# One group of value products for both heads of a pair, and query products ahead of the turn in odd steps

## What was changed

The value products of heads 2p and 2p + 1 are made together, at the beginning of step 2p + 2, before that step's turn; before, those of head n closed step n. A group now holds one half (256) of the query rows of both heads in one bank, so that a moving operand has two pieces of 256 or of 128 columns, one of each head. The tile `pT` holds both heads. In odd steps the query products stand ahead of the turn; in even steps the turn stays first of the two. ScalarE, VectorE and the ring follow the same order.

```diff
--- before.py
+++ after.py
@@ -78,12 +78,16 @@
 
     out = []
     b, l = n // HEADS, n % HEADS
-    if 0 <= n < N:
-        out += [(t[0], n) for t in TPARTS]
+
+
+    if n % 2 == 0 and 2 <= n <= N:
+        out += [("av", n // 2 - 1, k) for k in range(2)]
+    turns, queries = [(t[0], n) for t in TPARTS if 0 <= n < N], []
     if 0 <= n + 2 < N:
-        out.append(("q", n + 2))
+        queries.append(("q", n + 2))
         if n % 2 == 0:
-            out.append(("rope", n // 2 + 1))
+            queries.append(("rope", n // 2 + 1))
+    out += queries + turns if n % 2 else turns + queries
     if 0 <= n + 3 < HEADS:
         out.append(("w", n + 3))
     if 0 <= n - 1 < HEADS:
@@ -99,8 +103,6 @@
                 out += [(stage, b - 1, u)] if stage == "xT" else [(stage, b - 1, u, k) for k in range(2)]
         elif 2 <= n < N + 2:
             out.append(("o", n - 2, stage))
-    if 0 <= n < N:
-        out.append(("av", n))
     return out
 
 
@@ -172,7 +174,7 @@
         qlat = [sb(f"qlat{i}", [P, 2, SEQ], F32R) for i in range(2)]
         q_rope = sb("q_rope", [P, 2, SEQ], F32R)
         prob = sb("prob", [P, PALL], F32)
-        pT = [sb(f"pT{i}", [P, PALL], F32R) for i in range(2)]
+        pT = [sb(f"pT{i}", [P, 2, PALL], F32R) for i in range(2)]
         nmax = sb("nmax", [P, SB], F32)
         rsum = sb("rsum", [P, SB], F32)
         rinv = sb("rinv", [P, SB], F32)
@@ -605,8 +607,8 @@
                             settled(("v", k, 1))
                         else:
                             pe.wait_ge(got_o[g], 32 * (p - PAIRS + 1))
-                        settled(("av", 2 * p))
-                        settled(("av", 2 * p + 1))
+                        settled(("av", p, 0))
+                        settled(("av", p, 1))
                     for i in blocks:
                         dst = claim(("o", k, i))
                         for hh in range(2):
@@ -616,18 +618,24 @@
                                                         start=(hh == 0 and c == 0), stop=(hh == 1 and c == 2))
                         last.then_inc(filled, 1)
 
-                def values(n):
-                    u = n // HEADS % 2
-                    if n % HEADS == 0 and n:
+                def values(p):
+
+                    b = 2 * p // HEADS
+                    if 2 * p % HEADS == 0 and b:
                         for sh in range(2):
-                            settled(("pk", n // HEADS, sh))
-                    dst = claim(("av", n))
-                    for j in range(SB):
-                        settled((TPART_OF[j], n))
-                        for c, (ki, pi) in enumerate(PASSES):
-                            last = nc.tensor.matmul(dst[:, P * j:SEQ], kv[ki][:, u, j, :], pT[pi][:, TCOL[j]:TCOL[j] + TLEN[j]],
-                                                    start=(j == 0 and c == 0), stop=(j == SB - 1 and c == 2))
-                    last.then_inc(filled, 1)
+                            settled(("pk", b, sh))
+                    for half in range(2):
+                        dst = claim(("av", p, half)).rearrange("p (h s) -> p h s", h=2)
+                        top = 2 * half + 2
+                        for j in range(top):
+                            for h in range(2):
+                                settled((TPART_OF[j], 2 * p + h))
+                            r0 = max(P * j, HS * half)
+                            c0, w = TCOL[j] + r0 - P * j, P * top - r0
+                            for c, (ki, pi) in enumerate(PASSES):
+                                last = nc.tensor.matmul(dst[:, :, r0 - HS * half:HS], kv[ki][:, b % 2, j, :], pT[pi][:, :, c0:c0 + w],
+                                                        start=(j == 0 and c == 0), stop=(j == top - 1 and c == 2))
+                        last.then_inc(filled, 1)
 
                 def turn_rows(c, u):
                     pe.wait_ge(x1_done, SB * c + u % SB + 1)
@@ -678,9 +686,13 @@
 
                 def step(n):
                     b, l = n // HEADS, n % HEADS
+                    if n % 2 == 0 and 2 <= n <= N:
+                        values(n // 2 - 1)
+                    if n % 2 and 0 <= n + 2 < N:
+                        queries(n + 2)
                     if 0 <= n < N:
                         turn_probs(n)
-                    if 0 <= n + 2 < N:
+                    if n % 2 == 0 and 0 <= n + 2 < N:
                         queries(n + 2)
                     if 0 <= n + 1 < N:
                         scores(n + 1)
@@ -711,8 +723,6 @@
                     cross("xT", turn_rows)
                     cross("xv", cross_values)
                     cross("xp", turn_cross_probs)
-                    if 0 <= n < N:
-                        values(n)
                 for n in STEPS:
                     step(n)
 
@@ -724,7 +734,15 @@
 
                 def turned_high(n):
                     for part, _, c, w in TPARTS:
-                        nc.scalar.copy(pT[0][:, c:c + w], full((part, n))[:, 0:w]).then_inc(pT_hi, 1)
+                        nc.scalar.copy(pT[0][:, n % 2, c:c + w], full((part, n))[:, 0:w]).then_inc(pT_hi, 1)
+
+                def values_high(p):
+                    for half in range(2):
+                        nc.scalar.copy(outT[0][:, p % 2, :, HS * half:HS * half + HS],
+                                       full(("av", p, half)).rearrange("p (h s) -> p h s", h=2)).then_inc(av_hi, 1)
+
+                def queries_high(m):
+                    nc.scalar.copy(qlat[0][:, m % 2, :], full(("q", m))).then_inc(q_hi, 1)
 
                 def rotate(p):
 
@@ -867,11 +885,15 @@
 
                 def step(n):
                     b, l = n // HEADS, n % HEADS
+                    m = n + 2
+                    if n % 2 == 0 and 2 <= n <= N:
+                        values_high(n // 2 - 1)
+                    if n % 2 and 0 <= m < N:
+                        queries_high(m)
                     if 0 <= n < N:
                         turned_high(n)
-                    m = n + 2
-                    if 0 <= m < N:
-                        nc.scalar.copy(qlat[0][:, m % 2, :], full(("q", m))).then_inc(q_hi, 1)
+                    if n % 2 == 0 and 0 <= m < N:
+                        queries_high(m)
                     if b >= 1:
                         cross_early(b - 1, l)
                     softmax_exp(n + 1, lambda: rotate(m // 2) if 0 <= m < N and m % 2 == 0 else None)
@@ -905,8 +927,6 @@
                         next_batch(b + 1, l)
                     if b >= 1:
                         cross_out(b - 1, l)
-                    if 0 <= n < N:
-                        nc.scalar.copy(outT[0][:, n // 2 % 2, n % 2, :], full(("av", n))).then_inc(av_hi, 1)
                     if (n + 3) % 2 == 0 and 0 <= n + 3 < HEADS:
                         rope_weights_high((n + 3) // 2)
                 for n in STEPS:
@@ -925,7 +945,14 @@
                     for k, (part, _, c, w) in enumerate(TPARTS):
                         name = (part, n)
                         dve.wait_ge(pT_hi, 3 * n + k + 1)
-                        lo(pT[1][:, c:c + w], ring_ap(name)[:, 0:w], pT[0][:, c:c + w], drained[bank_of(name)])
+                        lo(pT[1][:, n % 2, c:c + w], ring_ap(name)[:, 0:w], pT[0][:, n % 2, c:c + w], drained[bank_of(name)])
+
+                def values_low(p):
+                    for half in range(2):
+                        name, cols = ("av", p, half), slice(HS * half, HS * half + HS)
+                        dve.wait_ge(av_hi, 2 * p + half + 1)
+                        lo(outT[1][:, p % 2, :, cols], ring_ap(name).rearrange("p (h s) -> p h s", h=2), outT[0][:, p % 2, :, cols],
+                           drained[bank_of(name)])
 
                 def queries_low(m):
                     name = ("q", m)
@@ -1089,10 +1116,14 @@
 
                 def step(n):
                     b, l = n // HEADS, n % HEADS
+                    m = n + 2
+                    if n % 2 == 0 and 2 <= n <= N:
+                        values_low(n // 2 - 1)
+                    if n % 2 and 0 <= m < N:
+                        queries_low(m)
                     if 0 <= n < N:
                         turned_low(n)
-                    m = n + 2
-                    if 0 <= m < N:
+                    if n % 2 == 0 and 0 <= m < N:
                         queries_low(m)
                     if 0 <= n + 1 < N:
                         maxima(n + 1)
@@ -1128,10 +1159,6 @@
                         for hh in range(2):
                             r, o = slice(64 * hh, 64 * hh + 64), slice(64 - 64 * hh, 128 - 64 * hh)
                             lo(q_rope[o, hh, :], r_sum[r, :], q_rope[r, hh, :], rot_lo)
-                    if 0 <= n < N:
-                        name = ("av", n)
-                        dve.wait_ge(av_hi, n + 1)
-                        lo(outT[1][:, n // 2 % 2, n % 2, :], ring_ap(name), outT[0][:, n // 2 % 2, n % 2, :], drained[bank_of(name)])
                     if b >= 1:
                         cross_late(b - 1, l)
```

## The program it belongs to

```python
q_lat = jnp.einsum('bhsd,hdr->bhsr', q_nope, wuk)
scores = jnp.einsum('bhsr,btr->bhst', q_lat, c_kv) + jnp.einsum('bhsd,btd->bhst', q_rope, k_rope[:, 0])
scores = scores / jnp.sqrt(jnp.float32(DN + DR))
scores = jnp.where(causal, scores, jnp.finfo(scores.dtype).min)
probs = jax.nn.softmax(scores, axis=-1)
out_lat = jnp.einsum('bhst,btr->bhsr', probs, c_kv)          # the value products
out = jnp.einsum('bhsr,hdr->bhsd', out_lat, wuv)
out = out.transpose(0, 2, 1, 3).reshape(b, s, H * DV)
return out @ w_out
```

## Where the time went without the edit

| what | value |
|---|---|
| time, median of 3 runs (lowest to highest) | 2653.14 us (2651.86 to 2654.89) |
| profiled execution: its time, its span | 2651.68 us, 2650.0 us |
| TensorE matmul busy | 2494.3 us (94%) |
| VectorE, ScalarE, GpSimd busy | 1776.5 us (67%), 1462.2 us (55%), 594.9 us (22%) |
| value products (line 628): matmuls, busy, idle before them | 1536, 262.7 us, 10.0 us |
| stretch 1200 to 1800 us: TensorE busy, granted clock | 592.07 of 600 us, 1.00 |

### One profiled run, no edit

How to read it: one execution, slowest core, us unless ns; L and a number is a source line. 1 busy time by engine, 2 the same in 40 slices (tenths; PEclk the granted TensorE clock), 3 DMA queues, 4 the chain that set the end, 5 groups by cost and what they waited for, 6 DMA issues and landing times. The chain is left out here.

```text
span 2650.0 us, 37955 instructions
## 1 busy us (share of the span) xinstructions
PE 2494.3 (94%) x13656; PEld 2133.0 (80%) x13656; DVE 1776.5 (67%) x3581; ACT 1462.2 (55%) x3196; POOL 594.9 (22%) x439
## 2 busy tenths in 40 slices
PE   7899999999999999999999999999999999548997
PEld 5788878888888888888888888888888888436775
DVE  3566655656777765556877755567777666558887
ACT  3655565665666665555666655556666555353221
POOL 0111122221112131211122222111121100246564
PEclk8999999999999999999999999999999999868999
DMA  5344443543432345333322443343233332312331
GB/s 202 112 157 153 157 163 133 189 149 119 135 100 84 102 158 179 108 101 121 100 79 99 155 165 120 107 128 101 79 98 116 120 123 87 145 66 70 111 103 72
DMA packets 165957, 322.38 MB, mean 122 GB/s; under 512 B 19984, under 2 KB 78096, under 8 KB 162832
## 3 DMA queue, kind: packets, MB, share of 16 engines
q1 hardware_dynamic: 165776, 320.00, 36.5%
HBM read 250.74 MB, written 69.21 MB: 121 GB/s over the span
## 5 line engine op out<-in xcount | busy, mean ns | idle before, releaser
L614 PE MATMUL ps<-wvo,outT 128*128 128x512 f32 x3072 | 741.6, 395 | 3.9 <-DVE cq L974 2.3
L614 PEld LDWEIGHTS ps<-wvo,outT 128*128 128x128 f32 x3072 | 566.4, 188 | 129.8 <-issue 11.8
L753 ACT ACTIVATE prob<-ps,nmax 128x512 f32<-128x512 f32 (+3 forms) x512 | 267.6, 525 | 341.6 <-DVE nmax L950 336.5
L994 DVE TENSOR_TENSOR y<-ps,y 128x512 f32<-128x512 f32 x512 | 330.8, 680 | 76.7 <-PE ps L614 74.0
L528 PE MATMUL ps<-cq,wabs 128*128 128x512 f32 x1152 | 301.0, 406 | 4.8 <-DVE wabs L922 4.8
L1200 POOL TENSOR_TENSOR r_turn<-r_turn,sin 128x512 f32<-128x512 f32 x64 | 82.8, 1293 | 964.2 <-ACT r_turn L738 964.2
L760 ACT ACTIVATE prob<-prob,rinv 128x512 f32<-128x512 f32 (+3 forms) x512 | 246.1, 552 | 63.5 <-DVE rinv L1111 63.5
L628 PEld LDWEIGHTS ps<-pT,kv 128*128 128x128 f32 x1536 | 245.4, 188 | 38.7 <-ACT k_turn L791 4.9
L628 PE MATMUL ps<-pT,kv 128*128 128x512 f32 (+3 forms) x1536 | 262.7, 320 | 10.0 <-DVE y L994 4.1
L950 DVE TENSOR_REDUCE nmax<-ps 128x1 f32<-128x512 f32 (+3 forms) x512 | 251.6, 491 | 17.4
L528 PEld LDWEIGHTS ps<-cq,wabs 128*128 128x128 f32 x1152 | 209.7, 191 | 44.7 <-DVE wabs L922 5.2
(11 more groups left out here) (177 smaller groups left out, 4563.4 us busy)
## 6 DMA issues: line engine op xcount, KB each, us to landing
wvo<-keep_o SPq DMA_DIRECT2D x192, 512.0 KB, 5.1
wabs<-keep_q SPq DMA_DIRECT2D x288, 192.0 KB, 2.5
keep_o<-wvo SPq DMA_DIRECT2D x64, 512.0 KB, 5.3
wv_raw<-wvp SPq DMA_DIRECT2D x16, 1152.0 KB, 6.7
keep_q<-wabs SPq DMA_DIRECT2D x96, 192.0 KB, 2.7
pw_raw<-wdm SPq DMA_DIRECT2D x30, 512.0 KB, 4.8
wq_raw<-wqp SPq DMA_DIRECT2D x32, 256.0 KB, 2.7
y<-x SPq DMA_DIRECT2D x4, 2048.0 KB, 12.8
```

The lines of the kernel that those rows point to most:

```text
L614: last = nc.tensor.matmul(dst, outT[oi][:, p % 2, hh, P * i:P * i + P], wvo[wi][:, hh, SEQ * g:SEQ * g + SEQ], start=(hh == 0 and c == 0), ...
L753: nc.scalar.activation(prob[:, PCOL[i]:PCOL[i] + P * (i + 1)], ps[:, bk, c0:c0 + P * (i + 1)], ACT.Exp, bias=nmax[:, i:i + 1], accum_out=r ...
L994: nc.vector.tensor_tensor(dst, full(name), dst, ALU.add).then_inc(drained[bank_of(name)], 1)
```

## Forecast, written ahead of the run

TensorE was taken as the bound, busy 592.07 of 600 us from 1200 to 1800 us. Value products give 11 us and idle time some 2, 13 in all: 2640 us, 2631 to 2650 in 8 cases of 10.

## On the chip

Change in run time: +0.31%.

The kernel takes 2661.68 us after the change (2660.43 to 2662.83, 8 runs) against 2653.1 before: 8.6 us more, a ratio of 1.0031 with a 95% interval of 1.002 to 1.0042. It is slower, where 13 us of gain was forecast.

A forecast was written before the change was run, and what follows sets the result against it.

The forecast's parts named there:

- Fewer, longer value products: TensorE's value products: 18 matmuls a pair for 24, a pair 3.53 us for 3.70, 11 us back over 64 pairs.
- The idle time before the values: TensorE ahead of the value products: of 10.0 us idle, some 2 us may go.
- The softmax has more room: Before the turn: queries (2.31 us busy) precede an odd turn, a pair's values (3.5 us) an even one; 1.85 us before.
- The waits should not grow: Waits at the turn and ring: normalising ended 1.13 us ahead of the turn, banks per pair unchanged; no added wait.
- The strongest way to slower: Odd steps: scores follow the turn while VectorE still subtracts; 0.5 us in 64 pairs, 32 us, 2672 us; slower 0.07.
- The second way: Value products: two-piece moving operands cost 10 ns each, 11.5 us in all, 2652 us; within 0.2% 0.13.

## Afterwards

### Why the prediction was wrong

The prediction said 2640 us, faster; the kernel took 2661.7, against 2653.1 before. It put the waits of the new order at nothing, and that is where it failed.

**The main cause.** The value products of an even step used to stand between the rope products of a pair and the scores that need them, one step later. The change took them away from there. The chain beside them (cosine product, rotation between the exponentials, sine product and sum, high part behind the normalising, VectorE's subtraction) takes 11.95 us in both kernels from the even step's first scores, but TensorE's work in that time fell from 13.68 to 11.7 us. So the rotated queries, which were 1.73 us early, are now what the scores of nearly every even head wait for: in 54 of 64 pairs the scores begin within 0.16 us of the subtraction's end, and the late starts add up to 29 us. With the rotated queries left out of the scores, so that no scores wait for them, the changed kernel took 2646.4 us, 15 us less and 8 under the kernel before, while the same edit left the kernel before where it was (0.9998). That wait turns the gain into a loss.

**Fewer, longer value products: right, but sized too small.** The forecast was 0.17 us a pair, 11 us. A pair's values fell from 3.70 to 3.46 us, 0.24 us, as the 512-column products kept a mean of 394 ns where 401 had been put in. With the products moved to the new place but not merged the kernel took 2686.0 us; against that the merging was worth 0.32 us a pair, 20 us by the trace and 23 by the times. Why products of 128 columns are poor value shows in the starts: scores of 128 columns mostly start 0.10 to 0.12 us apart, as their weight loads do (0.11 to 0.12), and those of 256 columns, twice the work, 0.12. The Trainium skill, page "TensorE: Matmul & The Clock Gate", section "Back-to-back issue gap", says that the spacing of matmuls in a stream is set by the weight load and the matmul together. The trace agrees with that in these two shapes.

**The idle time before the values: it moved.** Of 10.0 us the forecast took 2 off. Before the values 9.0 us went, but before the query products, which now come first in odd steps, the idle time grew from 4.8 to 14.0 us, by 9.2.

**The softmax has more room: right.** The odd turn was to have the queries ahead of it, the even turn a pair's values. The idle time before the turn fell from 11.2 to 5.2 us. With the queries put back behind the turn the kernel took 2674.4 us, with 23.6 us of waiting for the normalised probabilities.

**The waits should not grow: this is the step that failed.** The step put the new waits at nothing. It looked at one consumer only, the turn, and at the ring's count of banks. The scores of an even head have a second input, the rotated queries, and nothing in the sum asked how long before them their chain ends. The kernel before showed hardly any wait for it (1.8 us), because a slack of 1.73 us doesn't show in a list of waits; moving 1.85 us of values out of that stretch uses it up. In its place the runs showed late starts of 29 us in all, 15 of which came back when the wait was taken away.

**The strongest way to slower came near the size, by luck, with the wrong mechanism.** It named VectorE, late with the turned probabilities because the scores follow the turn at once, at 0.5 us a pair, 32 us. With the queries ahead of the turn and nothing else changed, the scores began 1.01 us after the turn and the kernel took 2658.4 us, 0.15% over the kernel before (0.06 to 0.25%). The change has a wait of 0.4 us in a normal pair, at that very place, but on the rotated queries. That price does not show as a wait for VectorE: in the profiled execution of that kernel TensorE was idle about as long as before, and the added time lies in five pairs, in each of which the granted clock stood at 0.50 for 3.4 us more. The second way, two-piece operands at 10 ns each, doesn't show: the 512-column products average 394 ns against 401 in one piece.

**The parts of the loss.** By the ratios of the runs, each against the one before it: the queries ahead of the turn 0.15%, the values' new place 1.0%, the merging -0.9%. They add up to the 0.31% because each starts where the last ended; in another order the parts differ, as the queries cost 4 us alone and save 13 in company with the new place. Of the place's 28 us the late scores can be nearly all: their late starts add up to 29 us with the values moved and not merged, and to 2 us with the queries' swap alone. But taking the wait away in the changed kernel gave only 15 us back by the times (17 by the ratios), as other waits, and more time at the lower clock, came in its stead, so what the place would cost without this wait was not isolated. One more part is seen: the projections of the next batch stand 10.5 us idle in three steps, 5.7 before; what they wait for there, the profile doesn't name.

The list of waits understates the matter: it charges 17.7 us to the rotated queries, where the starts add up to 29 us. In the normal pair the reported end of the last transpose (1218.77 + 1.26 = 1220.03) covers 0.25 of the 0.39 us by which the scores at 1220.17 are late. The Trainium skill, page "Perfetto Trace Analysis", section "Tensor Engine Instruction (MATMUL, LD_WEIGHTS)", says that TensorE's ends are estimates and not observed. No run here shows where a matmul really ends.

**An explanation that fell in part.** ScalarE's copies for the rotation stand between its exponentials, and it seemed that they matter only as a part of the chain that ends in this wait. That was wrong. With the copies ahead of the exponentials the changed kernel took 2626.8 us, 35 us less, but the kernel before took 2630.5, 23 us less, with the same edit. Only the difference, 12 us, can belong to the wait that the change brought; it is near the 15 us of the run without the wait. With the shorter chain the change seems a small gain again, 3.7 us between the medians: the times of the two kernels do not overlap, but the intervals of their ratios do (0.9879 to 0.9912 and 0.9899 to 0.9932).

### What to carry to other kernels

When products are moved, list every stretch that they leave, and for each one the producer chains that run beside it and end behind it; compare the chain's end with its consumer's start in the trace before, since a chain that ends just in time shows no wait. Read lateness on a pipelined TensorE from starts to starts, and not from the idle time alone. Test a suspected wait by taking the dependence away in both kernels: the control tells what the edit saves in any case.

### What the runs showed of the hardware

An idle stretch of TensorE can cost more than its own length. Ahead of the projections in step 25 (counted from 0) of the third batch, TensorE of the changed kernel stands idle for 4.3 us; stretches of that place, with busy us of PE, PEld, DVE, ACT and POOL, granted clock, DMA share and GB/s:

```profile
1636.70:1640.90 4.20, 0.00 (x0) 0.00 (x0) 3.66 (x10) 1.82 (x5) 4.15 (x2) 1.00 0.29 110
1641.00:1644.20 3.20, 3.20 (x15) 3.20 (x16) 0.00 (x0) 0.45 (x4) 0.00 (x0) 0.50 0.00 0
1644.50:1649.00 4.50, 4.50 (x25) 3.88 (x25) 1.95 (x4) 2.72 (x7) 0.00 (x0) 1.00 0.38 118
```

In the 3.2 us after it the granted clock is 0.50 (1.2 GHz), and then 1.00 (2.4 GHz) again; products of 256 columns start 0.21 us apart in the one and 0.12 in the other:

```profile
1643.19 0.41 PE L590 MATMUL ps<-px_lo,pw_hi 128*128 128x256 f32 x1
1643.40 0.41 PE L590 MATMUL ps<-px_hi,pw_lo 128*128 128x256 f32 x1
...
1644.68 0.28 PE L590 MATMUL ps<-px_hi,pw_hi 128*128 128x256 f32 x1
1644.80 0.28 PE L590 MATMUL ps<-px_lo,pw_hi 128*128 128x256 f32 x1
```

The 24 products take 4.44 us here and in the kernel before, where the idle time was 2.85 us, and 2.94 us in the kernel before with the rotation's copies ahead, where TensorE waited 1.25 us and the clock stayed at 1.00. So there the shorter wait saves 1.5 us on top of its own 1.6 us, in each of two batches.

The length of the idle stretch alone did not decide it. In the first batch the changed kernel had 1.87 us of idle time ahead of the same 24 products, the clock stayed at 1.00 and they took 2.95 us; with the rotated queries left out of the scores the idle time was 1.88 us, the clock then stood at 0.50 for 3.4 us and they took 4.44.
